# Flash attention with relative positions: tail columns reduced to one, and half transposes of 64 rows over three PSUM banks

### Which function is being tuned?

```python
def rel_shift(pos_score):
    B, H, S, _ = pos_score.shape
    padded = jnp.pad(pos_score, ((0, 0), (0, 0), (0, 0), (1, 0)))
    padded = padded.reshape(B, H, S + 1, S)
    return padded[:, :, 1:].reshape(B, H, S, S)
...
content_score = jnp.einsum('bshd,bthd->bhst', q + u_bias, k)
pos_score = jnp.einsum('bshd,thd->bhst', q + v_bias, p)
pos_score = rel_shift(pos_score)
score = (content_score + pos_score) / np.sqrt(D).astype(np.float32)
attn = jax.nn.softmax(score, axis=-1)
ctx = jnp.einsum('bhst,bthd->bshd', attn, v).reshape(B, S, D)
return ctx @ Wout + bout
```

### What does the change do?

The position product of the last chunk keeps one column past the end instead of 128. This one column no longer has a bank of its own: it is made in column 129 (counted from 0) of the output's bank, comes out with VectorE's copy of the output of three tiles earlier, and GpSimd copies it to its place beside the chunk; the write of that chunk waits for it. The scratch table's rows are 4097 elements long instead of 4224. Each transpose of 128 rows becomes two of 64 rows, of the upper and the lower half of the queries; each half has a PSUM bank, and the pairs of banks rotate over three. ScalarE's copy reads both banks of a chunk, VectorE's two subtractions go by bank, and some waits and the order of SyncE's issues are changed to match.

```diff
@@ -1966,7 +1966,8 @@
     RING = 12
     AHEAD = 6
     POS = 12
-    W = seq + P
+    W = seq + 1
+    LEAD = POS // QT
     VW = 2 * HD + 1
     sc = 1.0 / (math.sqrt(C) * SCORE_SCALE)
 
@@ -1985,13 +1986,12 @@
         run_max = m.sb("run_max", [P, 2, QT])
         neg_max = m.sb("neg_max", [P, 2])
         r_sum = m.sb("r_sum", [P, 2])
-        o_all = m.sb("o_all", [P, 2, VW])
+        o_all = m.sb("o_all", [P, 2, VW + 1])
         o_sum = m.sb("o_sum", [P, 2, HD])
         o_out = m.sb("o_out", [P, 2, HD])
         g_ps = m.psum("g_ps", [P, CH])
-        tail_ps = m.psum("tail_ps", [P, 512])
         s_ps = m.psum("s_ps", [P, CH])
-        t_ps = m.psum("t_ps", [P, 8, P])
+        t_ps = m.psum("t_ps", [P, 3, 8, HD])
         o_ps = m.psum("o_ps", [P, 512])
 
         const_in, zeros_made = m.sem("const_in"), m.sem("zeros_made")
@@ -2007,6 +2007,7 @@
         scored, added, maxed, exped = m.sem("scored"), m.sem("added"), m.sem("maxed"), m.sem("exped")
         turned, hi_made, lo_half, weighed = m.sem("turned"), m.sem("hi_made"), m.sem("lo_half"), m.sem("weighed")
         o_copied, o_step, ctx_made = m.sem("o_copied"), m.sem("o_step"), m.sem("ctx_made")
+        edge_made = m.sem("edge_made")
         stored = [m.sem(f"stored{p}") for p in range(2)]
         ctx.callback(m.clear_semaphores)
         block = ctx.enter_context(nc.Block())
@@ -2014,6 +2015,18 @@
         def head_of(g):
 
             return g // batches, g % batches
+
+        def bank_of(n, i):
+
+            return (2 * n + i) % 3
+
+        def banks(n):
+
+            return sorted((bank_of(n, 0), bank_of(n, 1)))
+
+        def by_half(tile):
+
+            return tile.rearrange("p k (a q) -> p a k q", a=2)
 
         @block.sync
         def _(sp):
@@ -2073,10 +2086,12 @@
 
             def write_g(n):
                 t, c = n // QT, n % QT
-                wide = CH + (P if c == QT - 1 else 0)
+                wide = CH + (1 if c == QT - 1 else 0)
                 sp.wait_ge(g_copied, n + 1)
+                if c == QT - 1:
+                    sp.wait_ge(edge_made, t + 1)
                 if n >= 4 * QT:
-                    sp.wait_ge(added, n - 4 * QT + 1)
+                    sp.wait_ge(added, n - 4 * QT + (QT if c == 0 else 1))
                 sp.dma_start(g_tab[t % 4, :, c * CH:c * CH + wide], g_sb[:, c * CH:c * CH + wide]).then_inc(g_out[c], 16)
 
             def read_pos(n):
@@ -2096,9 +2111,12 @@
             for i in range(8, 15):
                 load_piece(0, i)
             for n in range(N + 3):
+                last = n % QT == QT - 1
+                if n >= 3 and last:
+                    read_pos(n - 3)
                 if n < N:
                     write_g(n)
-                if n >= 3:
+                if n >= 3 and not last:
                     read_pos(n - 3)
                 slot = n - POS
                 g, at = slot // per_head + 1, slot % per_head
@@ -2132,10 +2150,10 @@
                     return [(q, x0, x1, shift) for q, x0, x1, shift in ((here, lo, edge, 2 + seq - B), (after, edge, hi, 1 - B))
                             if x1 > x0]
 
-                def high(to, lo, hi):
+                def high(to, lo, hi, fresh=True):
                     for q, x0, x1, shift in parts(lo, hi):
                         nc.tensor.matmul(to[:, x0 - lo:x1 - lo], qv_sb[:, g % 2, q], p_sb[:, h % 2, 0, shift + x0:shift + x1],
-                                         start=(x0 == lo), stop=False, skip_group_check=True)
+                                         start=(fresh and x0 == lo), stop=False, skip_group_check=True)
 
                 def low(to, lo, hi, half):
                     src = slice(half * HD, (half + 1) * HD)
@@ -2149,12 +2167,14 @@
                 first = c * CH
                 if not low_rows:
                     if c == QT - 1:
-                        high(tail_ps[:, 0:P], seq, W)
+                        if t >= 1:
+                            pe.wait_ge(o_copied, t)
+                        high(o_ps[:, VW:VW + 1], seq, W, fresh=t < LEAD)
                     high(g_ps[:, 0:512], first, first + 512)
                     high(g_ps[:, 512:CH], first + 512, first + CH)
                 else:
                     if c == QT - 1:
-                        low(tail_ps[:, 0:P], seq, W, 1)
+                        low(o_ps[:, VW:VW + 1], seq, W, 1)
                     low(g_ps[:, 0:512], first, first + 512, 0)
                     low(g_ps[:, 512:CH], first + 512, first + CH, 1).then_inc(placed, 1)
 
@@ -2183,10 +2203,12 @@
 
             def turn(n):
                 pe.wait_ge(exped, n + 1)
+                if n >= 1:
+                    pe.wait_ge(lo_half, 2 * n - 1)
                 for k in range(8):
-                    if n >= 1 and k % 4 == 0:
-                        pe.wait_ge(lo_half, 2 * n - 1 + k // 4)
-                    tr = nc.tensor.transpose(t_ps[:, k, :], s_sb[:, n % RING, k * P:(k + 1) * P], id_sb[:])
+                    for half, bank in enumerate(banks(n)):
+                        src = slice(half * HD, (half + 1) * HD)
+                        tr = nc.tensor.transpose(t_ps[:, bank, k], s_sb[src, n % RING, k * P:(k + 1) * P], id_sb[src, src])
                 tr.then_inc(turned, 1)
 
             def weigh(n):
@@ -2194,8 +2216,8 @@
                 g, i = t // tiles, t % tiles
                 if i == 0 and c == 0:
                     pe.wait_ge(v_in[g % 2], 32 * (g // 2 + 1))
-                if c == 0 and t >= 1:
-                    pe.wait_ge(o_copied, t)
+                if c == 0:
+                    pe.wait_ge(o_copied, LEAD + t)
                 pe.wait_ge(hi_made, n + 1)
                 for k in range(8):
                     nc.tensor.matmul(o_ps[:, 0:VW], hi_sb[:, n % 2, k, :], v_sb[:, g % 2, c * 8 + k, :],
@@ -2242,18 +2264,27 @@
 
             def low_part(n):
                 dve.wait_ge(hi_made, n + 1)
-                for half in range(2):
-                    ks = slice(half * 4, half * 4 + 4)
-                    nc.vector.tensor_tensor(lo_sb[:, n % 2, ks], t_ps[:, ks], hi_sb[:, n % 2, ks],
-                                            ALU.subtract).then_inc(lo_half, 1)
+                for i in range(2):
+                    bank = bank_of(n, i)
+                    half = banks(n).index(bank)
+                    nc.vector.tensor_tensor(by_half(lo_sb[:, n % 2])[:, half], t_ps[:, bank],
+                                            by_half(hi_sb[:, n % 2])[:, half], ALU.subtract).then_inc(lo_half, 1)
+
+            def take_first_edge(j):
+                dve.wait_ge(placed, QT * (j + 1))
+                if j >= 2:
+                    dve.wait_ge(edge_made, j - 1)
+                nc.vector.tensor_copy(o_all[:, (j + LEAD) % 2, VW:VW + 1], o_ps[:, VW:VW + 1]).then_inc(o_copied, 1)
 
             def take_output(t):
                 dve.wait_ge(weighed, QT * (t + 1))
-                nc.vector.tensor_copy(o_all[:, t % 2], o_ps[:, 0:VW]).then_inc(o_copied, 1)
+                dve.wait_ge(edge_made, min(t + LEAD - 1, n_tiles))
+                wide = VW + 1 if t + LEAD < n_tiles else VW
+                nc.vector.tensor_copy(o_all[:, t % 2, 0:wide], o_ps[:, 0:wide]).then_inc(o_copied, 1)
 
             def finish(t):
                 par = t % 2
-                dve.wait_ge(o_copied, t + 1)
+                dve.wait_ge(o_copied, LEAD + t + 1)
                 nc.vector.reciprocal(r_sum[:, par:par + 1], o_all[:, par, 2 * HD:VW]).then_inc(o_step, 1)
                 nc.vector.tensor_tensor(o_sum[:, par], o_all[:, par, 0:HD], o_all[:, par, HD:2 * HD],
                                         ALU.add).then_inc(o_step, 1)
@@ -2263,7 +2294,9 @@
                 nc.vector.tensor_scalar(o_out[:, par], o_sum[:, par], r_sum[:, par:par + 1], 1.0 / V_SCALE,
                                         ALU.mult, ALU.mult).then_inc(ctx_made, 1)
 
-            for n in range(1 - AHEAD, N + 2):
+            for n in range(1 - POS, N + 2):
+                if n <= 0 and n % QT == 0:
+                    take_first_edge((n + POS) // QT - 1)
                 if 0 <= n - 1 + AHEAD < N:
                     add_max(n - 1 + AHEAD)
                 if n >= 1 and n % QT == 0:
@@ -2280,15 +2313,17 @@
                 act.wait_ge(placed, n + 1)
                 if t >= 1:
                     act.wait_ge(g_out[c], 16 * t)
-                if c == QT - 1:
-                    nc.scalar.activation(g_sb[:, seq:W], tail_ps[:, 0:P], ACT.Copy)
                 nc.scalar.activation(g_sb[:, c * CH:(c + 1) * CH], g_ps[:], ACT.Copy).then_inc(g_copied, 1)
 
             def high_part(n):
                 act.wait_ge(turned, n + 1)
                 if n >= 2:
                     act.wait_ge(weighed, n - 1)
-                nc.scalar.activation(hi_sb[:, n % 2], t_ps[:], ACT.Copy).then_inc(hi_made, 1)
+                first, second = banks(n)
+                if n >= 1 and second - first == 2:
+                    act.wait_ge(lo_half, 2 * n)
```

(14 more changed lines are left out.)

### What does the profiler show before the change?

How to read it: one execution, slowest core, us unless ns; L and a number is a source line. 1 busy time by engine, 2 the same in 40 slices (tenths; PEclk the granted TensorE clock), 3 DMA queues, 4 the chain that set the end, 5 groups by cost and what they waited for, 6 DMA issues and landing times. The chain is left out here.

```text
span 4912.9 us, 111359 instructions
## 1 busy us (share of the span) xinstructions
PE 4598.8 (94%) x42376; PEld 3086.3 (63%) x42376; DVE 3864.4 (79%) x7469; ACT 3970.4 (81%) x5063; POOL 661.9 (13%) x740
## 2 busy tenths in 40 slices
PE   7789797869999999999999999999999999978996
PEld 4467565536666666666666666666666666656674
DVE  7689654848888888888888888888888888867676
ACT  3377543649999999999999999999999999964542
POOL 3255432520000000000000000000000000002120
PEclk9999898979999999999999999999999999989998
DMA  6787433789999999999999999999999999961112
GB/s 185 206 193 178 109 103 124 237 273 335 359 363 342 360 356 347 345 352 357 351 355 358 340 347 360 348 361 359 357 340 352 359 339 341 338 216 43 43 34 69
DMA packets 521306, 1367.50 MB, mean 278 GB/s; under 512 B 54080, under 2 KB 238528, under 8 KB 515968
## 3 DMA queue, kind: packets, MB, share of 16 engines
q1 hardware_dynamic: 494016, 1320.13, 76.9%
q0 software_dynamic: 18112, 32.56, 2.6%
q10 hardware_dynamic: 8704, 8.39, 0.9%
HBM read 707.53 MB, written 653.33 MB: 277 GB/s over the span
## 5 line engine op out<-in xcount | busy, mean ns | idle before, releaser
L2247 DVE TENSOR_TENSOR f_lo<-f_t_ps,f_hi 128x512 f16<-128x512 f32 x2048 | 1319.6, 686 | 362.2 <-ACT f_hi L2291 308.8
L2297 ACT ACTIVATE f_s<-f_s,f_neg_max 128x1024 f32<-128x1024 f32 x1024 | 1171.8, 1144 | 3.1 <-DVE f_neg_max L2240 2.9
L2189 PE MATMUL f_t_ps<-f_id,f_s 128*128 128x128 f32 x8192 | 1121.9, 280 | 9.4 <-DVE f_lo L2247 9.4
L2285 ACT ACTIVATE f_g<-f_g_ps 128x1024 f32<-128x1024 f32 x1024 | 1051.4, 1027 | 90.9 <-PE f_g_ps L2144 49.9
L2189 PEld LDWEIGHTS f_t_ps<-f_id,f_s 128*128 128x128 f32 x8192 | 871.8, 140 | 377.4 <-issue 296.1
L2291 ACT ACTIVATE f_hi<-f_t_ps 128x1024 f16<-128x1024 f32 x1024 | 1050.6, 1026 | 13.2 <-PE f_t_ps L2189 12.4
L2233 DVE CUSTOM_DVE_ANT_0 f_s<-f_s_ps,f_s,f_run_max 128x1024 f32<-128x1024 f32 x768 | 979.9, 1276 | 32.1 <-issue 18.7
L2201 PE MATMUL f_o_ps<-f_v,f_hi 128*128 128x129 f16 x8192 | 651.2, 221 | 0.4 <-ACT f_hi L2291 0.4
L2137 PE MATMUL f_g_ps<-first_p,first_qv 128*128 128x512 f16 (+1 forms) x2240 | 617.8, 365 | 28.6 <-DMA first_p<-p_tab 20.4
L2171 PE MATMUL f_s_ps<-f_k,f_qc 128*128 128x512 f16 x2048 | 611.8, 380 | 26.5 <-DVE f_run_max L2233 25.7
L2201 PEld LDWEIGHTS f_o_ps<-f_v,f_hi 128*128 128x128 f16 x8192 | 563.8, 98 | 12.1 <-ACT f_hi L2291 0.5
(11 more groups left out here) (230 smaller groups left out, 5819.7 us busy)
## 6 DMA issues: line engine op xcount, KB each, us to landing
f_s<-g_tab SPq DMA_DIRECT2D x1024, 512.0 KB, 6.1
g_tab<-f_g SPq DMA_DIRECT2D x768, 512.0 KB, 4.8
g_tab<-f_g SPq DMA_DIRECT2D x256, 576.0 KB, 4.4
qk_t<-qkv_qk_o SPq DMA_DIRECT2D x32, 512.0 KB
q_tab<-tab_qo SPq DMA_DIRECT2D x16, 1024.0 KB, 5.2
win_q<-qk_t POOLq DMA_DIRECT2D x60, 256.0 KB, 8.3
win_v<-v_strips SPq DMA_DIRECT2D x64, 224.0 KB
v_strips<-qkv_v_o SPq DMA_DIRECT2D x128, 88.0 KB
```

Source lines behind the costliest of these rows:

```text
L2189: tr = nc.tensor.transpose(t_ps[:, k, :], s_sb[:, n % RING, k * P:(k + 1) * P], id_sb[:])
L2247: nc.vector.tensor_tensor(lo_sb[:, n % 2, ks], t_ps[:, ks], hi_sb[:, n % 2, ks], ALU.subtract).then_inc(lo_half, 1)
L2285: nc.scalar.activation(g_sb[:, c * CH:(c + 1) * CH], g_ps[:], ACT.Copy).then_inc(g_copied, 1)
L2297: nc.scalar.activation(s_sb[:, n % RING], s_sb[:, n % RING], ACT.Exp, bias=neg_max[:, t % 2:t % 2 + 1], scale=sc).then_inc(exped, 1)
```

### How long did it take before?

| | |
|---|---|
| median of the timed runs | 4915.91 us (4907.15 to 4916.09) |
| the profiled execution's own time | 4914.82 us |
| its span in the trace | 4912.9 us |
| TensorE matmul busy | 4598.8 us (94%) |
| TensorE weight load busy | 3086.3 us (63%) |
| ScalarE busy | 3970.4 us (81%) |
| VectorE busy | 3864.4 us (79%) |
| GpSimd busy | 661.9 us (13%) |
| DMA | 1367.50 MB, mean 278 GB/s |

### What was expected?

TensorE was taken to set the flash stage's pace at 3.205 us a chunk, with ScalarE taking over at 3.10; (3.10 - 3.205) x 1024 = -107 us gave 4812 us, range 4770 to 4880.

### What happened to the run time?

Slower: a run takes 0.9% more time than it did.

| | before | changed |
|---|---|---|
| median of the timed runs | 4915.36 us (4907.15 to 4916.09) | 4957.52 us (4952.84 to 4962.40) |
| ratio to before | | 1.009, 95% interval 1.0072 to 1.0107 |
| the profiled execution's own time | 4914.82 us | 4952.84 us |
| its span | 4912.9 us | 4951.0 us |
| TensorE matmul busy | 4598.8 us (94%) | 4374.1 us (88%) |

A forecast was written before the change was run, and what follows sets the result against it.

The forecast's parts named there:

- Its sum: Flash stage: 3.10 us a chunk in place of 3.205, over 1024 chunks, makes -107 us, nearly all on the path.
- to charge nothing for the transfers: Scratch table transfers: last chunk's write waits for a new GpSimd copy, reads are issued several chunks ahead; nothing charged.
- The term that was put at nothing: The same uncharged transfers of the scratch table in the flash stage: no cost, as reads are issued several chunks ahead.
- Half transposes on TensorE: Each chunk's transposes, as pairs with half the moving columns, take 0.4 us less; TensorE then needs about 2.75 us.
- ScalarE's copies keep their size: Flash stage: ScalarE's copy of the numerators keeps its size; without the tail copy ScalarE is busy 3.01 us a chunk.
- The pace without late reads: Flash stage: ScalarE takes over the path from TensorE, 3.10 us a chunk with most idle time and hand-overs staying.
- The way to the other side: Table pitch 4097 makes DMA engines some 4% slower, chunks about 3.25 us, 4960 us; chance of slower 0.13.

The follow-up runs named there:

- the early edge at 4224: Changed kernel with rows 4224 elements apart, write issued before read, and each last chunk's write carrying the edge of the tile before: 4851.24 us, ratio 0.9863.

### Why was the prediction wrong?

It forecast 4812 us; measured were 4957.5 us where the kernel before took 4915.4, a loss of 42. Its sum was a win of 107 us (which leads from 4915.9 to about 4809, 3 below the time it stated).

- **Main cause of the outcome: the row pitch of the scratch table.** With rows 4097 elements apart the DMA engines moved 340 GB/s at a share of 1.00. With the old 4224 put back, and nothing else of the change undone but the values of the wrapped elements, they moved 354 GB/s at 0.99 and the kernel took 4848.6 us. The pitch costs 109 us, the rest of the change wins 67 (4915.4 - 4848.6).
- **The step that failed** was to charge nothing for the transfers: the prediction said that VectorE "has room" and that reads are issued several chunks ahead, so that they are never late. This took the time to landing as given while the DMA share already stood at 0.98. Writes landed after 6.4 us in place of 4.8, SyncE waited for them 159.6 us of 500 in place of 15.6 before it could issue reads, VectorE stood 0.23 us a chunk before the sum of scores in place of 0.04, TensorE waited for VectorE (39.7 us of 500 in place of 4.8) and ScalarE for TensorE (41.5 us before its position copies). That VectorE waits for reads is read from the landings: of 60.2 us of such waits 58.1 ended within 0.35 us of one. The lead of several chunks was eaten up by this chain.
- **The term that was put at nothing has two parts.** The pitch is the larger, 109 us. The other stays with the old pitch: 4848.6 us is still 37 above the forecast. There, too, VectorE stood 0.10 us a chunk before the sum of scores, and in stretches of eight chunks without a late read a chunk took 3.07 us against 3.16 on the mean. At 3.07 us for the whole stage the transfers would have to move 353 x 3.16 / 3.07 = 363 GB/s, an estimate from the 353 GB/s at a share of 0.99 between 1500 and 4000 us. The highest rate of the stretches of 200 us read in the kernel before was 361. So the likely limit at the old pitch is the transfers' own rate; it is argued from these rows, and the one run that bears on it speaks for it: with a one-column edge that needn't be waited for and the old order of issues, SyncE's wait for landings fell from 103 to 24 us of 500 and the kernel took 4851.2 us, the same.
- The Trainium skill, DMA: Bandwidth & Descriptors, section "Where 436 GB/s comes from", puts the limit of HBM for one core at about 358 GB/s. The traces agree roughly: 353 over 2500 us at the old pitch, and a little more, 361, in two stretches of 200 us of the kernel before (1300 to 1500 and 3200 to 3400 us).
- **Half transposes on TensorE: their own saving was right, TensorE's total was not.** Forecast were 0.4 us less a chunk; the transposes are busy 105.4 us for 154 chunks in place of 170.7 for 156, 0.41 us less each, and from the first transpose to the first product with the values it took 0.59 us (3009.67 to 3010.26) in place of 0.93. The two halves run together: 16 of 225 ns each end within 0.66 us. But TensorE was forecast to need 2.75 us a chunk and was busy 2.97 (457.56 us for 154), 0.20 less than before where 0.42 were forecast. Of the 0.41 us only 0.34 reached the next product; what took the rest is not shown. And the half transposes alone, over the two banks of before, lose: the kernel took 5011.6 us, since transposes, ScalarE's copy and VectorE's two subtractions then form a ring of 3.24 us a chunk.
- **ScalarE's copies keep their size: right.** 1021 and 1024 ns in place of 1026 and 1027, and no tail copy.
- **The pace without late reads came near, by another way.** Forecast were 3.10 us a chunk, set by ScalarE; measured were 3.07 where no read was late, 0.11 below the 3.18 of the kernel before in such stretches, and 0.105 were forecast. But ScalarE didn't set it alone: with the old pitch it was busy 466 us of 500 and stood 32.7 us before its position copies behind TensorE, which was busy 472.
- **The way to the other side** that the prediction gave was transfers some 4% slower, for 4960 us. This is what came, in size: 5% more engine time a byte, 4957.5 us. Its two reasons were row starts that shift by 4 bytes and reads at a stride of a power of two, and they don't hold: the changed kernel with a pitch of 4225, whose starts shift as much, took 4863.5 us, and with a pitch of 8193, which has both, 4863.3. That the size fits is thus in part luck.
- The Trainium skill, DMA: Bandwidth & Descriptors, section "How a descriptor splits into AXI transactions", says that a transaction must start at a multiple of 256 bytes, so that a descriptor which starts elsewhere begins with a transaction that is used only in part. By that rule the writes with a pitch of 4225 and of 8193 would be as slow as those with 4097; the runs leave room for about the 15 us between 4224 and 4225 at most.
- **What stays open** is what the memory does at 4097. The cost falls with the gap between written rows: 4957.5 us with none, 4945.6 with 8 bytes, 4884.0 with 64, 4863.5 with 512. But in these runs the row stride moves away from 16384 bytes by the same amounts, so that rows that share short stretches of memory and rows at nearly this stride can't be told apart. An exact stride of 16384 isn't needed (4099 is slow), and in the kernel before, which had more room, rows that touch are not slow; there each starts at a multiple of 512 bytes. Nor is it settled whether reads or writes are slow. Packets of 4096 bytes belong to both and took 190 ns in place of 180. Those of 4100 bytes are writes alone, of each tile's last chunk, and took 167.6 ns with 4097 against 162.9 with 4224; they took 170.9 with the early edge at 4224, though, so what runs beside them weighs as much. The filled columns gave the wrapped elements wrong values in all pitches of the changed kernel but 4097; 4099 has them too and is slow, so they don't explain the fast ones.

### What carries over to other kernels?

When the DMA share stands near 1.00, a change that shortens compute can meet the transfers next: work out what GB/s the new pace needs, and keep the layout in HBM out of the change or measure it alone. Cutting a padded row to its exact length moved 1.1% fewer bytes and cost 5% of engine time a byte; here the gap was worth keeping. A wait on landings that is small before can't be taken as slack: here it grew from 15.6 to 159.6 us of 500 when writes landed 1.6 us later, and in SyncE's ordered queue it delayed the reads behind it. To part compute from transfers in one trace, compare the mean pace with that of stretches in which nothing came late.

### What did the runs show of the hardware?

- Skewed writes and reads of 4 KB packets beside each other: a row pitch of 16388 bytes gave 190 ns a packet and 12.7% of them over 200 ns; 16896 bytes gave 180 ns and 8.1%. Reads at a stride of 32768 bytes did no harm (178 ns).
- Float32 transposes of 64 rows, the two halves into two PSUM banks, run in pairs on TensorE: 16 in 0.66 us against 8 whole ones in 1.09 us.
